# Row maxima of causal attention: query blocks as four column tiles, and one shared projection of keys and values

### What does this kernel compute?

```python
x = x0                                      # (2, 512, 512)
xn = layernorm(x)
q = (xn @ wq.T + bq).reshape(b, t, 32, 16)
k1 = xn @ wk.T + bk                         # (b, t, 16): one head for all queries
v1 = xn @ wv.T + bv
s = einsum('bqhd,bkd->bhqk', q, k1) / 4
attn = einsum('bhqk,bkd->bqhd', softmax(where(tril, s, -inf)), v1)
ffn = oct_linear(silu(oct_linear(xn, Wg)) * oct_linear(xn, Wu), Wd)
out = x + attn.reshape(b, t, 512) @ wo.T + bo + ffn
# oct_linear: W is made ternary (threshold = half its mean magnitude, W -> -1/0/+1 times a scale),
# and its 8 x 8 component products become one matrix of 8 signed copies
```

### Which lines change?

Row scores: a matmul now handles 32 queries of one head and only the keys up to the end of these queries (32, 64, ..., 512), and the four heads of a group write the four column tiles of 32 output partitions. Blocks 2a and 2a + 1 lie in two neighbouring banks. The mask is a selector of 32 columns times a mask 64 or 32 wide, one matmul per head and block. A group takes 128 matmuls (64 masks, 64 scores) in five units, and the units are issued in three visits per step (at s = 0, 3, 6) in place of six. VectorE takes eight reductions per group, each over two banks. The layout of the maxima in DRAM changes with it.

Keys and values: the projection has 32 columns (16 keys, 16 values) and four column tiles, each with 256 tokens. The result goes once to DRAM and comes back six times as the bands of the keys; values are turned with two transposes of 128 x 128.

First work: ScalarE expands one of gate's four blocks; VectorE's thresholds, casts and expansions stand in another order, and the ternary form and one expansion of the down weights come ahead of the first hidden. The early rows come at every second hidden from the tenth on.

```diff
-UNITS = [(1, (0, 1, 2, 3), 2), (0, (0, 1, 2, 3), 4), (2, (0, 1), 1), (2, (2, 3), 1), (3, (0, 1), 1), (3, (2, 3), 1)]
-UNIT_AT = {0: 0, 2: 1, 3: 2, 5: 3, 7: 4, 9: 5}
+QB = 32
+NQ = T // QB
+UNITS = [(0, ((3, 0), (2, 8 * QB))), (0, ((4, 0), (1, 10 * QB))), (2, ((6, 0), (0, 14 * QB))), (0, ((7, 0),)), (2, ((5, 0),))]
+FREE = [-1, 1, 0, 2, 3]
+VISITS = [(0,), (1, 2), (3, 4)]
+TURN_BANKS = [7] + [4] * (NG - 1)
+VISIT_AT = {0: 0, 3: 1, 6: 2}
-ROWS_AT = {10 + NU * g + n: (g, n) for g in range(EARLY) for n in range(NU)}
-MAXIMA_EARLY = {18: 0}
-BY_ACT = (2, 3)
+ROWS_AT = {10 + 2 * (len(VISITS) * g + v): (g, v) for g in range(EARLY) for v in range(len(VISITS))}
+MAXIMA_EARLY = {17: 0}
+BY_ACT = ((3,), (2, 3), (2, 3))
...
             def load_maxima(g):
-                sp.dma_start(m_dram[g], mrows[:, g % 2, :]).then_inc(mrow_st[g % 2], 16)
+                sp.dma_start(m_dram[g].rearrange("h r (s q) -> (r s) h q", q=QB),
+                             mrows[:, g % 2, :].rearrange("s (h q) -> s h q", h=GH)).then_inc(mrow_st[g % 2], 16)
...
+            sp.wait_ge(kf_ready, 1)
+            sp.dma_start(kv_dram, kvt[:]).then_inc(kv_st, 16)
+            sp.wait_ge(kv_st, 16)
+            sp.wait_ge(xt_ready, NT)
+            for r in range(len(PAIRS)):
+                sp.dma_start(kfull[r * HD:(r + 1) * HD, :].rearrange("e (j t) -> e j t", j=KT),
+                             kv_dram.rearrange("(j e) t -> e j t", j=KT)[0:HD]).then_inc(kfull_ld, 16)
             store_low(0)
...
             def maxima(g, n):
-                nc.vector.tensor_reduce(negm[:, g % 2, heads[0]:heads[-1] + 1, t], src, axis=AX.X, op=ALU.max,
-                                        negate=True).then_inc(rows_used, 1)
+                first, blocks = UNITS[n]
+                bank = 4 * (g < EARLY) + first
+                for a, col in blocks:
+                    keys = 2 * QB * (a + 1)
+                    last = nc.vector.tensor_reduce(negm[:, g % 2, 2 * a:2 * a + 2], ps[:, bank:bank + 2, col:col + keys],
+                                                   axis=AX.X, op=ALU.max, negate=True)
+                last.then_inc(rows_used, 1)
...
-            def project_kv(b):
+            def project_kv():
                 for c in range(DC):
-                    last = nc.tensor.matmul(ps[0:KV, 6 + b, :], wkv_sb[:, c, :], xnT[:, c, b * T:(b + 1) * T],
-                                            start=c == 0, stop=c == DC - 1)
+                    for j in range(KT):
+                        last = nc.tensor.matmul(ps[j * KV:(j + 1) * KV, 6, 0:KN], wkv_sb[:, c, :], xnT[:, c, j * KN:(j + 1) * KN],
+                                                start=c == 0, stop=c == DC - 1)
                 last.then_inc(k_ready, 1)
...
             def scores_by_row(g, n):
-                if g or n >= 2:
-                    pe.wait_ge(rows_used, NU * g + n - 1)
-                t, heads, per = UNITS[n]
-                keys = (t + 1) * P
-                for at in range(len(heads) // per):
-                    bank = 4 * (g < EARLY) + 2 * (n % 2) + at
-                    diag = ps[:, bank, 0:per * keys].rearrange("p (h k) -> p h k", h=per)[:, :, keys - P:keys]
-                    nc.tensor.matmul(diag, identb[:], maskq[:].unsqueeze(1).to_broadcast([P, per, P]),
-                                     start=True, stop=False, skip_group_check=True)
-                    for a in range(per):
-                        at_q = (g % SLOTS) * GW + heads[at * per + a] * T + t * P
-                        last = nc.tensor.matmul(ps[:, bank, a * keys:(a + 1) * keys], qstack[0:BANDS, at_q:at_q + P],
-                                                kstack[0:BANDS, (g // GB) * T:(g // GB) * T + keys],
-                                                start=False, stop=a == per - 1, skip_group_check=True)
+                if NU * g + FREE[n] > 0:
+                    pe.wait_ge(rows_used, NU * g + FREE[n])
+                first, blocks = UNITS[n]
+                bank = 4 * (g < EARLY) + first
+                for a, col in blocks:
+                    end = col + 2 * QB * (a + 1)
+                    for odd in range(2):
+                        for h in range(GH):
+                            nc.tensor.matmul(ps[h * QB:(h + 1) * QB, bank + odd, end - (2 - odd) * QB:end], pick[:],
+                                             maskq[:, 0:(2 - odd) * QB], start=col == 0, stop=False, skip_group_check=True)
+                for a, col in blocks:
+                    for odd in range(2):
+                        keys = QB * (2 * a + odd + 1)
+                        for h in range(GH):
+                            at_q = (g % SLOTS) * GW + h * T + keys - QB
+                            last = nc.tensor.matmul(ps[h * QB:(h + 1) * QB, bank + odd, col:col + keys], qstack[0:BANDS, at_q:at_q + QB],
+                                                    kstack[0:BANDS, (g // GB) * T:(g // GB) * T + keys],
+                                                    start=False, stop=True, skip_group_check=True)
                 last.then_inc(rows_ready, 1)
```

More of the change, by code:

```diff
@@ L32 @@
 ROWS = BANDS + 2
-KV = BANDS + HD
+KV = 2 * HD
+KT = P // KV
+KN = TOK // KT
 QSLOTS = 2
@@ L52 @@
 MDT_AT = {6: (0, 3), 7: (3, 6), 8: (6, 9), 9: (9, MF)}
-ROWS_AT = {10 + NU * g + n: (g, n) for g in range(EARLY) for n in range(NU)}
-MAXIMA_EARLY = {18: 0}
-BY_ACT = (2, 3)
-BUILT = [0, DC, 2 * DC - len(BY_ACT), 3 * DC - 2 * len(BY_ACT)]
-EXPANDED_AT = {2: (0, 0), 3: (0, 1), 4: (1, 0), 5: (1, 1)}
+ROWS_AT = {10 + 2 * (len(VISITS) * g + v): (g, v) for g in range(EARLY) for v in range(len(VISITS))}
+MAXIMA_EARLY = {17: 0}
+BY_ACT = ((3,), (2, 3), (2, 3))
+BUILT = [sum(DC - len(by) for by in BY_ACT[:w]) for w in range(4)]
+BUILT_ACT = [sum(len(by) for by in BY_ACT[:w]) for w in range(4)]
+DOWN_FIRST = (0, 2)
+EXPANDED_AT = {2: (1, 3, 0), 3: (1, 3, 1)}
 DOWN_EVEN = [{4: (0, 1), 5: (1, 2), 6: (2, 3), 8: (3, 4), 9: (4, 5)},
@@ L62 @@
 DOWN_STEPS = 3 * NT // 2
-DOWN_ADDED = {3 * j + a: (2 * j + b - 1, n) for j in range(NT // 2) for a, b, n in ((1, 1, 4), (3, 2, 2))}
+DOWN_ADDED = {3 * j + a: (2 * j + b - 1, n) for j in range(NT // 2) for a, b, n in ((1, 1, 2), (3, 2, 0))}
 MAXIMA_AT = 3
@@ L111, in build @@
         bq_sb = sb("bq_sb", [P, DC])
-        bkv_sb = sb("bkv_sb", [KV, 1])
+        bkv_sb = sb("bkv_sb", [P, 1])
         bo_sb = sb("bo_sb", [P, D])
@@ L131, in build @@
         qhigh = ends[1].bitcast(BF16)[:, 4 * T:12 * T].rearrange("p (u t) -> p u t", u=B * DC)
-        kvf = early[0:KV, 2 * D:2 * D + TOK]
+        kvt = sb("kvt", [P, KN])
+        kfull = early[0:BANDS, 2 * D:2 * D + TOK]
         kfirst = early[0:BANDS, TT * D:TT * D + TOK // 2].bitcast(BF16)
@@ L158, in build @@
         identb = sb("identb", [P, P], BF16)
[L159 to L162, removed]
+        pick = sb("pick", [P, QB], BF16)
+        maskq = sb("maskq", [P, 2 * QB], BF16)
+        negm = sb("negm", [P, 2, NQ])
+        mparts = sb("mparts", [P, 2, 2, NQ], BF16)
+        mrows = sb("mrows", [2 * NQ, 2, P], BF16)
         rden = sb("rden", [P, 2, NB])
@@ L291, in _ @@
         def _(pool):
-            for m in (identf, ident16, identb, maskq):
+            for m in (identf, ident16, identb, pick, maskq):
                 nc.gpsimd.memset(m[:], 0.0).then_inc(filled, 1)
@@ L296, in _ @@
             nc.gpsimd.memset(v_sb[:, :, HD:VW], 1.0).then_inc(filled, 1)
-            pool.wait_ge(filled, 7)
+            pool.wait_ge(filled, 8)
             nc.gpsimd.memset(kstack[BANDS:ROWS, :], 1.0).then_inc(filled, 1)
-            pool.wait_ge(filled, 8)
+            pool.wait_ge(filled, 9)
             for m in (identf, ident16, identb):
@@ L302, in _ @@
                                         pattern=[[-1, P]], channel_multiplier=1).then_inc(consts, 1)
[L303 to L304 removed]
+            nc.gpsimd.affine_select(out=pick[:], in_=pick[:], compare_op=ALU.not_equal, fill=1.0, base=0,
+                                    pattern=[[-1, QB]], channel_multiplier=1).then_inc(consts, 1)
+            nc.gpsimd.affine_select(out=maskq[0:QB, :], in_=maskq[0:QB, :], compare_op=ALU.is_ge, fill=MASKED, base=0,
+                                    pattern=[[-1, 2 * QB]], channel_multiplier=1).then_inc(consts, 1)
             def rsqrt(t):
@@ L386, in q_second, with kv_full @@
                 nc.scalar.activation(qlow[:, u % QSLOTS, 0, :], qrest[u], ACT.Copy).then_inc(q2_ready, 1)
[L388 to L391, removed]
+            def kv_full():
+                act.wait_ge(k_ready, 1)
+                nc.scalar.activation(kvt[:], ps[:, 6, 0:KN], ACT.Identity, bias=bkv_sb[:, 0:1]).then_inc(kf_ready, 1)
             def k_first():
-                act.wait_ge(kf_ready, B)
-                nc.scalar.activation(kfirst, kvf[0:BANDS], ACT.Copy).then_inc(k1_ready, 1)
+                act.wait_ge(kfull_ld, 16 * len(PAIRS))
+                act.wait_ge(q_ready, B * DC)
+                nc.scalar.activation(kfirst, kfull, ACT.Copy).then_inc(k1_ready, 1)
             def k_cast():
```

(145 more changed lines are left out.)

46 lines of the change are left out of this document (17 added, 29 removed).

### Where does the old version spend its time?

How to read it: one execution, slowest core, us unless ns; L and a number is a source line. 1 busy time by engine, 2 the same in 40 slices (tenths; PEclk the granted TensorE clock), 3 DMA queues, 4 the chain that set the end, 5 groups by cost and what they waited for, 6 DMA issues and landing times.

```text
span 331.3 us, 5087 instructions
## 1 busy us (share of the span) xinstructions
PE 318.6 (96%) x1909; PEld 153.8 (46%) x1909; DVE 223.7 (68%) x376; ACT 162.7 (49%) x284; POOL 102.0 (31%) x137
## 2 busy tenths in 40 slices
PE   6899999998999999899999999999999999999995
PEld 2544444444554445444545445545554454444441
DVE  4679984996455765776787687768876886851224
ACT  1526278757533333654555446544645464453420
POOL 4110003848444444432223213312332232222220
PEclk9999999999999999999999999999999999999999
DMA  8961000263100000010111011001101110000003
GB/s 251 383 220 35 32 32 33 81 184 117 35 0 3 0 0 4 0 32 22 50 49 32 23 50 50 26 28 50 49 15 39 49 36 17 34 3 33 35 33 127
DMA packets 16825, 18.94 MB, mean 57 GB/s; under 512 B 3969, under 2 KB 13185, under 8 KB 16801
## 3 DMA queue, kind: packets, MB, share of 16 engines
q1 hardware_dynamic: 15984, 18.06, 17.1%
q10 hardware_dynamic: 816, 0.56, 0.5%
HBM read 13.23 MB, written 5.37 MB: 56 GB/s over the span
## 4 chain that ended last, share of the span: by engine, by line
PE 77%; DVE 11%; issue 4%; ACT 2%; DMA 2%; SPq 2%; POOL 1%; POOLq 0%; DVEq 0%; ACTq 0%
PE ps L851 16%; PE ps L942 10%; PE ps L882 9%; PE ps L931 9%; PE ps L909 9%; PE ps L785 8%; PE ps L959 7%; DVE negm L685 6%; PE ps L905 4%; PE ps L791 2%; SPq L243 2%; DVE xnT L715 1%; DMA x_sb<-x 1%; PE ps L776 1%; PE ps L868 1%
## 5 line engine op out<-in xcount | busy, mean ns | idle before, releaser
L685 DVE TENSOR_REDUCE negm<-ps 128x4 f32<-128x1024 f32 (+2 forms) x96 | 98.6, 1037 | 21.3 <-PE ps L909 21.3
L851 PE MATMUL ps<-xhl,mgu 128*128 128x512 f16 (+1 forms) x352 | 78.9, 379 | 0.0
L503 ACT ACTIVATE mgu<-ps 128x512 f32<-128x512 f32 x80 | 47.3, 597 | 43.5 <-PE ps L931 42.0
L503 ACT ACTIVATE early<-ps 128x512 f32<-128x512 f32 x80 | 47.2, 596 | 41.4 <-PE ps L931 39.9
L931 PE MATMUL ps<-raw,kstack 98*128 98x512 bf16 x160 | 59.7, 380 | 0.1
L909 PE MATMUL ps<-kstack,raw 96*128 96x256 bf16 (+3 forms) x256 | 56.2, 299 | 0.0
L882 PE MATMUL ps<-mdT,hbuf 128*128 128x512 f16 (+1 forms) x176 | 52.4, 378 | 0.0
L851 PEld LDWEIGHTS ps<-xhl,mgu 128*128 128x128 f16 (+1 forms) x352 | 34.5, 99 | 38.5 <-issue 0.6
L905 PE MATMUL ps<-maskq,identb 128*128 128x128 bf16 (+2 forms) x176 | 43.0, 244 | 3.8 <-DVE negm L685 3.6
L344 POOL TENSOR_SCALAR_AFFINE_SELECT mgu<-mgu 128x512 f32<-128x512 f32 x32 | 20.3, 635 | 65.8 <-ACT mgu L503 65.6
L344 POOL TENSOR_SCALAR_AFFINE_SELECT early<-early 128x512 f32<-128x512 f32 x32 | 20.3, 634 | 63.5 <-ACT early L503 63.3
(11 more groups left out here) (92 smaller groups left out, 306.2 us busy)
## 6 DMA issues: line engine op xcount, KB each, us to landing
raw<-q_parts SPq DMA_DIRECT2D x96, 64.0 KB, 2.3
q_parts<-hbuf SPq DMA_DIRECT2D x8, 256.0 KB, 2.3
out<-x_sb SPq DMA_DIRECT2D x8, 256.0 KB, 2.0
early<-wqT SPq DMA_DIRECT2D x1, 1024.0 KB, 7.8
x_sb<-x SPq DMA_DIRECT2D x2, 512.0 KB, 11.9
wo_sb<-woT SPq DMA_DIRECT2D x1, 1024.0 KB, 15.7
q_parts<-hbuf SPq DMA_DIRECT2D x8, 128.0 KB, 1.7
raw<-wg SPq DMA_DIRECT2D x1, 680.0 KB, 9.6
```

The lines of the kernel that those rows point to most:

```text
L503: nc.scalar.activation(dst, ps[:, 4 + s % 2, :].rearrange("p (h q) -> p h q", h=GH), ACT.Exp, scale=float(HD) ** -0.5).then_inc(exp_ready, 1)
L685: nc.vector.tensor_reduce(negm[:, g % 2, heads[0]:heads[-1] + 1, t], src, axis=AX.X, op=ALU.max, negate=True).then_inc(rows_used, 1)
L851: last = nc.tensor.matmul(ps[0:rows, bank, :], w[:, c, m * P:m * P + rows], xh[:, c, t], start=c == 0 and h == 0, stop=c == DC - 1 and h == 1)
```

### How long did it take before?

| what | before |
|---|---|
| median of 3 runs | 334.55 us (334.45 to 335.13) |
| the profiled execution, time | 333.03 us |
| its span | 331.3 us |
| PE matmuls busy | 318.6 us (96%), 1909 instructions |
| VectorE (DVE) busy | 223.7 us (68%) |
| ScalarE (ACT) busy | 162.7 us (49%) |
| granted clock of TensorE | 1.00 in every stretch |
| PE in the chain of work that ended last | 77% |
| L685, DVE, the row maxima | 96 reductions, 98.6 us, 1037 ns each; 21.3 us idle before them |
| L909 and L905, PE, row scores and their masks | 256 and 176 matmuls; 9% and 4% of the chain |
| L851, PE, gate and up projections | 352 matmuls; 16% of the chain |

### Did it help?

Run time went down by 2.9%.

The changed kernel takes 324.77 us (median of 4 runs, 324.42 to 325.06) against 334.5 us before (4 runs beside them): ratio 0.9714, 95% interval 0.9682 to 0.9747. It is faster, by 9.7 us; 322.5 us was forecast. The profiled span fell from 331.3 to 322.6 us, by 8.7 us. The difference of 1 us lies probably in the kernel before: wherever its granted clock is on record, its executions took 332.5 to 333.4 us at a mean clock of 1.00 and 334.2 to 334.9 us at about 0.995, while all four of the changed kernel were at 1.00.

What follows compares the result with a forecast made beforehand. The prediction took TensorE to bound the kernel and summed 5.2 (keys and values) + 3 (row scores) + 1.5 (entry wait) + 2.5 (fewer visits), about 12 us less, to 322.5 us, range 314 to 340.

Steps and rivals of the forecast that it cites:

- TensorE sets the time: Whole kernel: TensorE is busy 96% of the span and bounds it, so the prediction counts PE time.
- Keys and values, 5.2 us: Front: projection falls from 6.87 to 1.7 us, 5.2 us less; VectorE's earlier thresholds let the first hidden follow at once.
- Row scores, 2.9 us of TensorE per group: Row scores: score quads 1.97 plus 16 mask quads 0.96 us, against 3.1 before; 0.2 less per group, 3 us in all.
- The strongest way to a slower kernel: Row scores: quads at 0.12 us make a group 4.2 us, about 343 us in total; chance of slower 0.25.
- Three visits instead of six, "2 to 3 us" of waits: Attention loop: step of 10.9 us, some 0.4 above its matmuls; about half comes back, 2 to 3 us in 14 steps.
- The entry into the loop, 1.5 us: Before the loop: rows end before the last hidden, which removes the 1.52 us wait.
- 8.2 us of shorter work: Front and row scores: the terms of 5.2 us for keys and values and 3 us for row scores.
- 4.0 us of shorter waits: Loop and its entry: the terms of 1.5 us for the removed wait and 2.5 us for three visits.

### Why was the prediction right, and where its terms were off?

**TensorE sets the time: right.** It is busy 96% of the span before and after. Its busy time fell from 318.6 to 309.2 us, 9.4 us, and its idle time rose from 12.7 to 13.4: in sum the gain is shorter work on TensorE (the short gaps between its matmuls counted in), and none of it is shorter waiting. Issuing the masks of the row scores a second time, 1024 short matmuls and nothing else, made the changed kernel 8.3 us slower (333.09 against 324.77 us).

**Keys and values, 5.2 us: right in size, with a condition that had been put in one half sentence.** The projection's hold on TensorE fell from 6.87 to 1.87 us, and the first hidden (the first call of the gate and up projections) starts 5.06 us earlier. At the first transposes of the down weights 4.80 us of that are left, because two waits for VectorE's products of the first hidden calls, 0.60 and 1.10 us, stand where one wait of 0.99 us stood. That VectorE's reordered work should let it follow at once is what makes this a gain: the new projection with the old order took 336.83 us, 3.0 us more than the kernel before, because TensorE then idled 4.52 us at the first transposes of the down weights, which VectorE hadn't expanded yet, and then ran at a granted clock of 0.60 and 0.55 for 4 us. The new order with the old projection took 333.3 us, 0.5 us less than the kernel before. Projection and order together, without the new row scores, took 329.83 us, 4.0 us less.

**Row scores, 2.9 us of TensorE per group: the sum was right, both of its terms were off.** The prediction priced a quad (four matmuls, one in each column tile) of short matmuls at 0.06 us; measured are 0.0325 us (the masks issued twice), which makes a group about 1.84 (4352 columns at 2.37 per ns) + 16 x 0.0325 = 2.36 us. And it left out a fixed price: each visit to the column-tiled row scores between full-array matmuls costs TensorE about 0.2 us beyond its columns and quads, read between hidden calls with three visits per group and with five. Three visits make 0.6 us per group, and 2.36 + 0.6 = 2.96 us; the three visits in the trace add up to 0.68 + 1.21 + 1.06 = 2.95 us. Against 3.1 us before, the gain is 0.15 us per group there, a little less than the 0.2 that was forecast; that the two errors cancelled so nearly is luck. In the loop the gain was larger: TensorE is busy 3.7 us less between the first and the last weighted sum, where the row scores are the only matmuls that changed; the forecast had 3 us for all 16 groups. One of the three visits there runs straight on into the turn of the maxima and the weighted sums, which use column tiles too, and so has no change back of its own; whether that is the difference, no run shows. The strongest way to a slower kernel, quads of 0.12 us, was ruled out by the same measurement.

**Three visits instead of six, "2 to 3 us" of waits: the step that failed.** The prediction read a step of 10.9 us from one pair of weighted sums, took 0.4 us of it as time above the matmuls, and expected half of that back in 14 steps. The mean step was 11.19 us, and there was less waiting to win than that: from the first to the last weighted sum TensorE was idle 2.29 us in all, 2.0 of them for VectorE's row maxima. Those 2.0 us are gone, but TensorE now waits 2.3 us for ScalarE's exponentials, and its idle time there is 2.73 us. So this term gave nothing. What few visits are worth shows when they are taken away, and it isn't mainly waits: with the same matmuls in five visits the kernel took 334.7 us, all of the gain gone, and of the 8.5 us by which its profiled span is longer, 5.5 are busy time of TensorE and 3.0 idle time. Column tiles pay here because they come in few visits.

**The entry into the loop, 1.5 us: mostly not gained.** The row scores now end before the last hidden call, which was to remove a wait of 1.52 us for VectorE. That wait went, but shorter ones took its place (0.62 us for the last hidden, 0.41 us for the copy of the turned maxima, 0.17 us for ScalarE), and up to the first weighted sum only 0.4 us were added to the 5.06 of the front.

**The main cause, then.** The change wins 9.7 us with two independent parts: the front (a projection that holds TensorE 5.0 us less, together with a VectorE and ScalarE order that keeps up; 4.0 us alone), and the row scores in column tiles with three visits (5.0 us alone, 328.77 us). Their ratios multiply to 0.973, the whole has 0.9714. The forecast of 12.2 us was made of 8.2 us of shorter work, which came in full, and of 4.0 us of shorter waits, of which nothing came: idle time rose by 0.7 us. By the profiled spans, which are 8.7 us apart, it was 3.5 us too high. The medians put it only 2.5 us off, probably because the kernel before ran at a lower clock in executions that its profile doesn't show; that is luck.

### What carries over to other kernels?

Matmuls with few output partitions can go four abreast in column tiles, and short ones cost little (0.03 us per quad here); what costs is changing between full-array and column-tiled work, here about 0.2 us per visit, so gather the tiled work in few, long visits. When the busiest engine gets a shorter stage, look at once at what the other engines have to deliver behind it: here the shorter projection alone made the kernel slower, until VectorE's work was put in the order in which TensorE now asks for it. Before pricing a wait, read how long the bounding engine is idle in that stretch, and ask which engine it will wait for next. A forecast that comes out right can still hold two errors that cancel; price its terms one by one.

### What did the runs show of the hardware?

- Short matmuls in different column tiles start close together: 16 of them, 32 or 64 columns wide, in 0.12 us, 7.5 ns each, and 1024 more of them made the kernel 8.3 us slower, 8 ns each. The Trainium skill, "TensorE: Matmul & The Clock Gate", section "Wait — 56ns, not 53.3ns?", says that the distance of starts never falls below about 25 ns however narrow the matmul; an estimate from that figure is 1.6 us for the 64 masks of a group. The trace disagrees for column tiles: by its 7.5 ns the 64 take about 0.5 us. The same page's section "Measured speedup vs the span model" gives about 4 ns of issue per tile within a pack; the trace's 7.5 ns are nearer to that.
- A visit of column-tiled matmuls between full-array ones carried about 0.2 us of TensorE that no row shows as a wait for another engine (0.19, 0.20 and 0.21 us in three visits of 1792, 1728 and 736 columns, between hidden calls). What in the array takes it, the runs don't tell.
- Behind a wait of TensorE its granted clock was lower in some traces: 0.60 and 0.55 over 4 us behind a wait of 4.52 us, where 16 matmuls took 5.30 in place of 3.62 us; 0.73 and 0.50 behind a wait of 1.52 us in the kernel with the front alone; and 0.53 and 0.62 over 4 us behind the same wait in the kernel with the new order alone, whose execution took 333.3 us, where three others at a mean clock of 1.00 took 331.6 to 331.8. The kernel before has that same 1.52 us wait, and its profiled execution kept the full clock. So a wait of this size can cost again as much as its own length, and not in each execution.
- Four of VectorE's expansions of the down weights took 3.66 us with the projection alone, in a stretch in which GpSimd was busy nearly all the time (73.5 to 77.3 us). In the kernel before four took 1.40 to 2.96 us. Whether GpSimd was the cause, no run separated.
